# The increments between a wait and its group are dropped in the local layers

### What is the reference?

```python
def attn_layer(x, Wqkv, qs, ksc, Wo):
    q, k, v = split_heads(x @ Wqkv)
    q, k = l2norm(q) * qs, l2norm(k) * ksc
    q = q * cos * scale + rotate_half(q) * sin * scale
    k = k * cos / scale + rotate_half(k) * sin / scale
    # per window of 32: 64 keys, scores * 8, mask, softmax, weighted values
    return local_attention(q, k, v) @ Wo

def ffn_layer(x, g, bln, W1, b1, W2, b2):
    xn = layernorm(x) * g + bln
    a, gate = split(xn @ W1 + b1)
    return a * gelu(gate) @ W2 + b2

for each of the 6 layers:
    x = attn_layer(shift_tokens(x), ...) + x
    x = ffn_layer(shift_tokens(x), ...) + x
```

### Which lines change?

The five semaphores and the increments on them go; every wait stays.

```diff
@@ local_layers
-        gate_begins, score_begins, weigh_begins, aggr_begins, affine_begins = (
-            sem(n) for n in ("gate_begins", "score_begins", "weigh_begins", "aggr_begins", "affine_begins"))
@@ VectorE, statistics
                 dve.wait_ge(stats_done, 3 * h + 1)
                 later(dve, ln_root, 3 * h)
-                dve.sem_inc(aggr_begins, 1)
                 for t in range(2):
                     last = dve.bn_aggr(ln_mv[:, t, :], ln_stats[:, t, :])
@@ ScalarE, take_normalised
                 act.wait_ge(xn_turned, h + 1)
                 later(act, values_made, h)
-                act.sem_inc(affine_begins, 1)
                 act.activation(xc[:, :], ring("xn")[:, 0:HALF], ACT.Identity, bias=lnb[:, ds(l, 1)],
@@ ScalarE, gates
                 later(act, hid_ready, 3 * (h - 1) + c + 1)
-                act.sem_inc(gate_begins, 1)
                 act.activation(gate[0:FF_ROWS[c], c, :], gate_ps(c), ACT.Gelu,
@@ TensorE, score
                     pe.wait_ge(masked, q + 2)
-                    pe.sem_inc(score_begins, 1)
                 for j in range(2 * part, 2 * part + 2):
@@ TensorE, weigh
                 pe.wait_ge(p_out, q + 1)
                 later(pe, o_out, q)
-                pe.sem_inc(weigh_begins, 1)
                 places = ((v[:, u, 0], vs[:, u, 1], v[:, u, 1], vs[:, u, 0]),
```

### Where does the old version spend its time?

The page is one execution under the profiler, slowest core; times in us unless marked ns, Lnnn a source line. Parts: engine busy times, 40 slices in busy tenths (PEclk is TensorE's granted clock), DMA queues, the critical chain, the costliest instruction groups (busy, mean ns, idle before and its releaser), DMA issues. The chain is left out here.

```text
span 1919.6 us, 78096 instructions
## 1 busy us (share of the span) xinstructions
PE 1804.1 (94%) x31832; PEld 1271.3 (66%) x31832; DVE 1403.3 (73%) x3018; ACT 1542.2 (80%) x3093; POOL 1526.5 (80%) x795
## 2 busy tenths in 40 slices
PE   7899657999999999999999999999999999999996
PEld 5566423667677766677676767677776777666765
DVE  3579545777777777777777777777777777777764
ACT  5567646888888888888888888888888888888873
POOL 2379859988888887988888888889887888878840
PEclk8889768999999999999999999999999999999998
DMA  3600000010103010012101031110121010210101
GB/s 98 183 1 1 1 23 21 25 45 22 45 25 97 24 45 25 22 44 80 45 22 44 25 89 32 38 32 22 44 80 45 22 45 25 55 34 25 44 25 44
DMA packets 50212, 79.90 MB, mean 42 GB/s; under 512 B 13212, under 2 KB 35534, under 8 KB 49102
## 3 DMA queue, kind: packets, MB, share of 16 engines
q1 hardware_dynamic: 49181, 73.95, 13.9%
q10 hardware_dynamic: 528, 1.05, 0.2%
q0 software_dynamic: 160, 0.00, 0.0%
HBM read 23.48 MB, written 3.57 MB: 14 GB/s over the span
## 5 line engine op out<-in xcount | busy, mean ns | idle before, releaser
L1220 POOL TENSOR_TENSOR rot<-raw,tab 128x1024 f32<-128x1024 f32 x192 | 453.2, 2360 | 190.3 <-DVE raw L1301 135.6
L1638 PE MATMUL ps_l<-wqkv,xT 128*128 128x512 f32 x1152 | 580.4, 607 | 8.9 <-ACT raw L1473 4.6
L1222 POOL TENSOR_TENSOR raw<-raw,tab 128x1024 f32<-128x1024 f32 x192 | 453.8, 2363 | 15.1
L1272 DVE TENSOR_REDUCE ps_l<-sq 128x8 f32<-128x512 f32 x384 | 263.2, 691 | 112.0 <-ACT sq L1467 111.5
L1467 ACT ACTIVATE sq<-ps_l 128x512 f32<-128x512 f32 x384 | 230.6, 601 | 51.7 <-PE ps_l L1638 47.9
L1638 PEld LDWEIGHTS ps_l<-wqkv,xT 128*128 128x128 f32 x1152 | 192.2, 193 | 100.3 <-issue 48.5
L1655 PE MATMUL ps_l<-ident,rot 128*128 128x128 f32 x1536 | 240.3, 280 | 17.7 <-POOL rot L1228 13.6
L1655 PEld LDWEIGHTS ps_l<-ident,rot 128*128 128x128 f32 x1536 | 178.2, 142 | 93.5 <-issue 59.6
L1473 ACT ACTIVATE raw<-ps_l 128x512 f32<-128x512 f32 x384 | 225.6, 601 | 12.4 <-POOL rot L1228 12.4
L1301 DVE TENSOR_TENSOR raw<-raw,ps_l 128x1024 f32<-128x1024 f32 x192 | 229.6, 1217 | 5.4
L1227 POOL TENSOR_TENSOR rot<-rot,raw 128x1024 f32<-128x1024 f32 x96 | 226.6, 2361 | 7.5
(11 more groups left out here) (222 smaller groups left out, 3473.2 us busy)
## 6 DMA issues: line engine op xcount, KB each, us to landing
vs<-v_l SPq DMA_DIRECT2D x48, 390.0 KB, 4.0
vs<-v_l SPq DMA_DIRECT2D x120, 130.0 KB, 3.3
vs<-v_l SPq DMA_DIRECT2D x48, 260.0 KB, 4.1
wqkv<-in_wqkv SPq DMA_DIRECT2D x6, 1536.0 KB, 7.6
lwo<-in_lwo SPq DMA_DIRECT2D x48, 64.0 KB
vw_flat<-vw_rows SPq DMA_DIRECT2D x4, 616.0 KB
vw<-vw_flat SPq DMA_DIRECT2D x4, 576.0 KB, 4.2
lw<-in_w SPq DMA_DIRECT2D x6, 341.0 KB
```

Of the source, the lines that this page charges most:

```text
L1220: pool.tensor_tensor(w, r, tab[:, u, 2 * k, t:t + 1, :].broadcast_to([P, HEADS, DH]), ALU.mult).then_inc(rot_step, 1)
L1222: pool.tensor_tensor(r, r, tab[:, u, 2 * k + 1, t:t + 1, :].broadcast_to([P, HEADS, DH]), ALU.mult).then_inc(rot_step, 1)
L1272: dve.tensor_reduce(n2[:, t, 8 * j:8 * j + 8], sq[:, i % NSQ, :].rearrange("p (h d) -> p h d", d=DH), X_AXIS, ALU.add).then_inc(n2_done, 1)
L1638: pe.matmul(ring("project", t, j), xT[:, b, c0:c0 + P], w, start=True, stop=True).then_inc(proj_made if j < 4 else values_projected[t], 1)
```

### What were the times without the change?

| | |
|---|---|
| median of three runs | 1926.45 us (1923.43 to 1927.55) |
| the profiled execution's own time | 1921.45 us |
| its span | 1919.6 us |
| granted TensorE clock, mean | 0.968 |
| PE busy | 1804.1 us, 94% |
| PEld (weight loads) busy | 1271.3 us, 66% |
| DVE (VectorE) busy | 1403.3 us, 73% |
| ACT (ScalarE) busy | 1542.2 us, 80% |
| POOL (GpSimd) busy | 1526.5 us, 80% |

### What was expected?

The prediction took TensorE to bound the local layers and priced all 528 dropped increments at zero, with perhaps a microsecond or two either way from shifting groups. It forecast 1928 us, range 1914 to 1942.

### What happened to the run time?

New time over old: 0.9954, so close to no change.

The changed kernel took 1916.46 us (median of 5 executions, 1914.45 to 1921.84) beside 1925.85 us (5 executions, 1923.43 to 1927.55): ratio 0.9954, interval 0.9938 to 0.9969. In a second measurement, 9 executions beside 14 of the kernel before, it gave 1919.75 us beside 1924.39 us: ratio 0.9969, interval 0.9954 to 0.9984. (The ratios compare whole sets of executions, not the two medians.) The gain is real, and smaller than the 9 us of the first measurement: in the second it is 4.6 us by the medians and 6.0 us by the ratio.

The account below looks back on a forecast made before the run.

Parts of the forecast that it names:

- TensorE sets the pace: In the local layers, 48 half-batches of about 33 us each, TensorE is busy for 94% of the span.
- The opening costs the same with and without the increment: On TensorE, a group starts 0.53 us after four transposes begin, with an increment or without, so dropping it gains nothing.
- 288 x 0 + 192 x 0 + 48 x 0, and perhaps a microsecond or two from groups that shift: Sum over TensorE, ScalarE and VectorE increments: each saves nothing; shifting groups give a microsecond or two either way.
- 288, 192 and 48 increments removed: Increments nobody waits on, 528 in all: 288 before score and weigh groups, 192 on ScalarE, 48 on VectorE.
- A wait on the group's own first weight load starts it later, 24 us: Strongest way to a slower end: half of the 0.17 us opening for 288 TensorE groups, 24 us, giving 1950 us.
- ScalarE and VectorE off the path: In the local layers, leaving VectorE or ScalarE sooner shows only if TensorE waited for it; their increments count 0.
- within 0.2%: Whole kernel's time almost unchanged: chance 0.42, against 0.25 for faster and 0.33 for slower by over 0.2%.

### Why was the prediction wrong?

The main cause of the measured gain, as far as traces locate it: the change takes 2.5 of TensorE's 1315.5 instructions per half-batch. That moves the ends of the 256-instruction blocks, in which TensorE's instructions are fetched, to other places in the groups of 64 tiny score matmuls, and at these places fewer of them make the engine wait for the next block. Between the first output projection and the 45th, 20 or 21 block ends stopped TensorE for over 0.3 us in five executions with 1315.5 instructions per half-batch, and 14 to 17 in four with 1313. These 44 half-batches took 1456.9 to 1459.9 us in the five and 1453.6 to 1455.8 us in the four: 3.1 us less in the mean. The timed gain is 4.6 us (1919.75 against 1924.39 us, ratio 0.9969, 0.9954 to 0.9984), and was 9.4 us in the first, smaller measurement (0.9954, 0.9938 to 0.9969). So some two thirds of the 4.6 us are located, or half of the 6.0 us that the ratio gives.

Time lost at all block ends fell by more, from 21.7 to 16.0 us in the mean. But some 2.4 of these 5.7 us lie behind the 45th output projection, and nothing was won there: from the 45th to the 47th the five took 54.2 us and the four 54.4 us. From the 45th to the last matmul the four even took 3.1 us longer (97.8 against 94.7 us); there TensorE's clock stood at the lower level for 22 to 26 us in the four, and for 10 to 22.5 us in the five. The traced executions as wholes therefore don't show the gain; the timed ones do, at equal mean clocks (0.967).

That these stalls are block ends is shown four ways. In each trace those of over 0.3 us inside score groups stand at one place modulo 256 in the stream. With 120 instructions put in far ahead they came 3 to 4 half-batches earlier, as worked out beforehand (3.6), and the 44 half-batches took 5.5 us longer. With two or three instructions per half-batch put back elsewhere in the changed kernel they returned to the half-batches of the kernel before, 21.5 us of them. And in the kernel before the matmuls went on 2.2 to 2.8 us after the start of a block transfer that had begun 0.9 to 2.2 us before the stop, in all 24 stops.

Point by point:

- "TensorE sets the pace": right. It holds 32.69 us per undisturbed half-batch with, without and with doubled increments.
- "The opening costs the same with and without the increment": right. The last transpose and the weigh group behind it lie 0.202 us apart before and after. Doubling all increments left 32.70 us per half-batch.
- The sum, "288 x 0 + 192 x 0 + 48 x 0, and perhaps a microsecond or two from groups that shift": this step failed. It priced each increment where it stands. An instruction also takes 64 bytes of the stream, and the stream has a period that beats against the half-batch: 1315.5 leaves 35.5 over five blocks and brings a cluster of stalls every 7.2 half-batches, 1313 leaves 33 and brings one every 7.8. Both have six clusters in the 44 half-batches, and those of the changed kernel cost less; the term that was put at nothing measured 3.1 us there, of a timed 4.6 us. The sign was on the table: the trace had TensorE waiting 19 times, up to 1.3 us, "for nothing that the profile shows" inside score groups (12.6 us in all), and that line was left out of the sum.
- "288, 192 and 48 increments removed": right as a count of lines, wrong as a count of instructions. 119 instructions went from TensorE, 4 from ScalarE and 1 from VectorE; elsewhere a plain wait took the place.
- "A wait on the group's own first weight load starts it later, 24 us": not seen. With only 144 such waits moved the ratio was 0.9988 (0.9976 to 1.0000).
- ScalarE and VectorE off the path: not contradicted; with their increments alone dropped the ratio was 0.9994 (0.9981 to 1.0007). A small share isn't excluded, as the last paragraph of this part says.
- The number, 1928 us, is 8 to 12 us too high; the range of 1914 to 1942 us held it by its width, as the block ends were no term of the sum. The side was wrong: within 0.2% was thought likeliest.

What stays open: the timed parts do not separate as cleanly as the traces. With only the 144 TensorE increments dropped whose removal lowers the count, the stalls fell to 16.3 us but the ratio to 0.9990 alone (0.9977 to 1.0004), and with the count put back the stalls rose to 21.5 us while the ratio stayed at 0.9984 (0.9972 to 0.9996), which leaves out 1. Part of the scatter is the clock. An estimate takes it out: each execution is brought to a mean clock of 0.967 at 1.15 us per 0.001, the slope over 85 executions of the kernel before, and means are compared. Then the changed kernel lies 5.8 us (4.2 to 7.4) under the kernel before, and with its count put back 2.0 us (1.2 to 2.9). With the increments of ScalarE and VectorE alone dropped it is 1.5 us (0.5 to 2.5), with TensorE's alone dropped 4.5 us (1.3 to 7.6), and with only the 144 that lower the count 2.4 us (0.8 to 3.9). By these figures the instruction count accounts for some 2 to 4 us, and beside it stands a second, small effect of some 2 us, in part of ScalarE's and VectorE's increments, that no trace here located. That the new places are better is an accident of counting, not a merit of fewer increments: with the same 1313 instructions per half-batch, but shifted by 120 instructions, the 44 half-batches took 1459.1 us, more than the 1457.0 us of the kernel before.

### What carries over to other kernels?

Where a fully unrolled engine runs long stretches of very short instructions, look for "issue" waits in the middle of a group and number that engine's instructions: stalls at one place modulo 256 were ends of fetched blocks here, and 120 increments upstream that nobody waited on moved them. A lower instruction count is no gain in itself: at the same count the shift lost all of it. A gain or loss of a few tenths of a per cent from such an edit should be tested with a shifted stream and with the kernel against itself before it is given to the edit's meaning. Count what an edit does to the instructions in the trace, not to the lines of code.

### What did the runs show of the hardware?

An increment on TensorE costs 0.151 us when 60 stand in a row and the engine has nothing else to do, and nothing measurable behind transposes or projections: doubling 288 of them left the half-batch at 32.70 us.

A block end cost up to 1.6 us in a group of 64 score matmuls, where 128 instructions pass in 0.8 us, but only 24 of the 98 that fell into such groups in the kernel before cost over 0.3 us. In the rest of the half-batch block ends cost mostly nothing.

More than half of the scatter of whole executions goes with TensorE's clock, which differs outside the changed loop. In 85 executions of the kernel before, time and mean granted clock (0.962 to 0.971) correlate at -0.77, some 1.15 us per 0.001. The stretches 0 to 366, 366 to 1800 and 1800 us to the end, in the kernel before (span 1919.6 us):

```profile
0.00:366.00 366.00, 282.31 (x2216) 187.56 (x2217) 222.12 (x612) 220.09 (x467) 246.70 (x218) 0.85 0.16 46
366.00:1800.00 1434.00, 1421.02 (x27605) 1009.10 (x27603) 1111.79 (x2255) 1249.21 (x2493) 1237.77 (x561) 1.00 0.15 41
1800.00:1935.00 135.00, 100.79 (x2013) 74.66 (x2012) 69.36 (x151) 72.89 (x135) 42.05 (x18) 0.95 0.12 33
```

and in its second profiled execution (span 1929.3 us):

```profile
0.00:366.00 366.00, 281.46 (x2135) 189.70 (x2144) 219.12 (x608) 217.08 (x461) 243.72 (x216) 0.83 0.16 46
366.00:1800.00 1434.00, 1418.24 (x27527) 1007.07 (x27526) 1109.93 (x2246) 1247.24 (x2488) 1235.03 (x560) 1.00 0.15 41
1800.00:1935.00 135.00, 110.74 (x2167) 81.83 (x2165) 73.68 (x165) 77.68 (x146) 47.64 (x21) 0.92 0.12 33
```

The third column from the end is the granted clock. The loop runs at the full 2.4 GHz in both; the first blocks (0.85 against 0.83) and the last stretch (0.95 against 0.92), where single stretches stand at the lower level, 1.2 GHz, go with the longer execution. Of the 9.7 us between the two, 3.1 us lie before the first output projection, 2.9 us in the 44 half-batches behind it, where the clock is full and the block stalls differ, and 3.6 us after them. The clock does not explain the gain: its mean over the timed executions of the second measurement was 0.967 for both the kernel before and the changed one.
